# Reordering the prologue of a fused conditional residual kernel: late fetches, N1A ahead of Q A, R gathers in a row

**Trace summary.** One profiled execution on the slowest core, in us unless ns is written; L12 is line 12 of the kernel. 1 busy time (PEld: TensorE's weight loads), 2 busy tenths in 40 slices (PEclk: granted clock), 3 DMA queues, 4 the chain that ended last, 5 costly groups with the idle time before them and its releaser, 6 DMA issues.

```text
span 344.3 us, 7616 instructions
## 1 busy us (share of the span) xinstructions
PE 335.5 (97%) x1587; PEld 269.8 (78%) x1587; DVE 253.5 (74%) x501; ACT 229.7 (67%) x636; POOL 188.0 (55%) x284
## 2 busy tenths in 40 slices
PE   7899998999999999999999999999999999999995
PEld 7845556878888888888888888888888888888884
DVE  2689989977777777777777777676777777777644
ACT  1149746767777777777686867676767777766640
POOL 1207898746656565655555556565455645565420
PEclk9999999999999999999999999999999999999999
DMA  7996692999889878888998797979898889886532
GB/s 190 413 406 165 147 323 79 245 312 296 240 255 240 251 241 253 254 242 229 248 250 255 232 263 233 255 238 251 241 241 268 224 252 243 240 246 200 182 124 93
DMA packets 53523, 82.30 MB, mean 239 GB/s; under 512 B 22513, under 2 KB 23026, under 8 KB 52866
## 3 DMA queue, kind: packets, MB, share of 16 engines
q1 hardware_dynamic: 47904, 62.81, 62.2%
q0 software_dynamic: 5296, 18.91, 17.9%
q10 hardware_dynamic: 306, 0.39, 0.5%
HBM read 62.16 MB, written 19.92 MB: 238 GB/s over the span
## 4 chain that ended last, share of the span: by engine, by line
PE 81%; DVE 7%; DMA 7%; issue 1%; SPq 1%; ACT 1%; ACTq 1%; POOL 0%; DVEq 0%; POOLq 0%
PE bank L447 50%; PE bank L398 12%; PE bank L317 8%; PE bank L455 4%; PE bank L454 4%; DMA n_sb<-w3t 3%; DMA w_rows<-w,small_sb 3%; PE bank L380 2%; DVE u_table L627 2%; DVE x_hl L627 1%; DVE n L627 1%; DVE w_b L627 1%; DVE s_sb L732 1%; DVE l_hl L627 0%; DVE l_sb L756 0%
## 5 line engine op out<-in xcount | busy, mean ns | idle before, releaser
L447 PE MATMUL bank<-n,x_hl 128*128 128x512 f32 x768 | 189.6, 396 | 0.0
L447 PEld LDWEIGHTS bank<-n,x_hl 128*128 128x128 f32 x768 | 140.2, 189 | 28.5
L949 POOL TENSOR_TENSOR zs<-zw 128x128 f32<-128x128 f32 x64 | 45.0, 703 | 106.9 <-DVE zw L773 106.8
L783 DVE SCALAR_TENSOR_TENSOR out_sb<-s_sb,beta_cols,bank 128x512 f32<-128x512 f32 x63 | 46.9, 747 | 59.4 <-issue 41.6
L926 POOL DMA_INDIRECT r_sb<-r_table,r_at x64 | 66.9, 1046 | 9.8 <-issue 2.6
L398 PE MATMUL bank<-g_hl,l_hl 128*128 128x512 f32 x189 | 53.7, 393 | 0.0
L627 DVE TENSOR_TENSOR x_hl<-x_f,x_hl 128x512 fp32r<-128x512 f32 x64 | 51.1, 798 | 2.0 <-ACT x_hl L516 0.8
L499 ACT CAST w_b<-w_table 128x64 fp32r x128 | 24.4, 243 | 41.5 <-issue 41.5
L529 ACT CAST g_hl<-bank 128x512 fp32r<-128x512 f32 x64 | 37.2, 582 | 17.3 <-PE bank L455 17.0
L493 ACT CAST u_sb<-u_table 128x256 fp32r x128 | 45.4, 403 | 2.0 <-issue 1.7
L627 DVE TENSOR_TENSOR g_hl<-bank,g_hl 128x512 fp32r<-128x512 f32 (+1 forms) x65 | 43.8, 676 | 2.4 <-ACT g_hl L529 2.3
(11 more groups left out here) (119 smaller groups left out, 299.2 us busy)
## 6 DMA issues: line engine op xcount, KB each, us to landing
x_f<-xt SPq DMA_DIRECT2D x64, 256.0 KB, 3.7
s_sb<-sum_batch SPq DMA_DIRECT2D x128, 128.0 KB, 3.8
out<-out_sb SPq DMA_DIRECT2D x63, 256.0 KB, 4.5
w_f<-w_batch SPq DMA_DIRECT2D x32, 128.0 KB
w_batch<-w_rows SPq DMA_DIRECT2D x1, 1792.0 KB, 8.5
u_table<-wpt SPq DMA_DIRECT2D x2, 512.0 KB, 6.1
wbase_sb<-wbase SPq DMA_DIRECT2D x1, 1024.0 KB, 9.1
n_sb<-w3t SPq DMA_DIRECT2D x1, 1024.0 KB, 11.5
```

The costliest lines, as they stand in the source:

```text
L447: nc.tensor.matmul(g_ps[even][:, :], x_hl[j][:, k, xp, :], n13[:, k, np_, :], start=(k == 0 and xp == 0 and np_ == 0), stop=False)
L783: nc.vector.scalar_tensor_tensor(out_sb[slot], s_sb[slot][:, :], beta_cols[:, bass.ds(t, 1)], out_ps[even][:, :], ALU.mult, ALU.add).then_ ...
L949: nc.gpsimd.tensor_tensor(zs[even][:, :], zw[even][:, 0:128], zw[even][:, 128:256], ALU.add).then_inc(zs_ready, 1)
```

**Starting point.**

| what | value |
|---|---|
| median of 3 runs | 345.45 us (345.32 to 346.59) |
| the profiled execution, its own time | 346.24 us |
| its span | 344.3 us |
| TensorE (PE) busy | 335.5 us, 97% |
| VectorE (DVE) busy | 253.5 us, 74% |
| ScalarE (ACT) busy | 229.7 us, 67% |
| GpSimd (POOL) busy | 188.0 us, 55% |
| granted TensorE clock | 1.00 |

**Computes.**

```python
x = x + einsum('bct,bcd->bdt', x, W0[subjects]) + bias[subjects][:, :, None]
x = x + x @ W_base.T + (((x @ Wt.T) @ A1[e].T) @ B1[e].T) @ Wp.T * scale1[e]
x = x + einsum('bct,bcd->bdt', x, W2[conditions])
x = x + x @ W3.T + ((x @ A3[a].T) @ B3[a].T) * scale3[a]
```

**Patch.** SyncE fetches bmt after wt, fetches x of pairs 1 to 3 only after the first group's W2, and stores the low half of the R table after the first part of W2. ScalarE issues the fetches of the adapter indices and W0 only once wpt has landed. TensorE runs N1A ahead of Q A, and the picked coupling after the column sums of n13 instead of ahead of the channel products. VectorE adds the diagonal of n3 ahead of the wait for Q A, the N1A sum ahead of the index rows, I to W2 ahead of the low halves of R, and in pair 0 the low part of z of pair 1 ahead of the splits of W2 and L; the picks of the bias come behind z. ScalarE splits W2 of group 1 and z of pair 1 earlier. GpSimd issues the four R gathers in a row ahead of bias chunks 2 and 3.

```diff
--- before.py
+++ after.py
@@ -237,9 +237,9 @@
             sp.dma_start(a3t_sb, a3t).then_inc(loaded["a3t"], 16)
             sp.dma_start(wbase_sb[:], wbase).then_inc(loaded["wbase"], 16)
             sp.dma_start(n3_sb[:], w3t).then_inc(loaded["w3t"], 16)
-            sp.dma_start(q3_sb, bmt).then_inc(loaded["bmt"], 16)
             sp.dma_start(a1t_sb, a1t).then_inc(loaded["a1t"], 16)
             sp.dma_start(wt_sb, wt).then_inc(loaded["wt"], 16)
+            sp.dma_start(q3_sb, bmt).then_inc(loaded["bmt"], 16)
 
             def fetch_x(t, j):
                 sp.dma_start(x_f[j][:, :, :].rearrange("p k n -> p (k n)"),
@@ -262,15 +262,16 @@
                 sp.dma_start(r_table[RANKS * hl:RANKS * hl + E1 * RK, :], qn_part.bitcast(f32)).then_inc(table_stored, 16)
                 sp.dma_start(r_table[RANKS * hl + E1 * RK:RANKS * hl + RANKS, :], q3_part.bitcast(f32)).then_inc(table_stored, 16)
 
-            for j in range(GP):
-                fetch_x(j, j)
+            fetch_x(0, 0)
             store_r_table(0, r_hi_ready, qn_hi, q3_hi)
-            store_r_table(1, r_lo_ready, qn_lo, q3_lo)
             sp.wait_ge(w2_plus_i, 1)
             sp.dma_start(w2_batch[0:FIRST, :], w2_rows[0:FIRST, :]).then_inc(w2_first_stored, 16)
+            store_r_table(1, r_lo_ready, qn_lo, q3_lo)
             sp.wait_ge(w2_first_stored, 16)
             for h in range(2):
                 fetch_w2(h, h)
+            for j in range(1, GP):
+                fetch_x(j, j)
             for t in range(GP, GP + 2):
                 sp.wait_ge(x_ready, t - GP + 1)
                 fetch_x(t, t - GP)
@@ -340,12 +341,12 @@
                 return q_sb[:, k, :, :].rearrange("p a b -> p (a b)")
 
             pe.wait_ge(loaded["a3t"], 16)
-            pe.wait_ge(q_ready, KT)
-            accumulate(bank[5][:, 0:128], both_q, lambda k: a3t_sb[:, k, :]).then_inc(qat_done, 1)
             pe.wait_ge(loaded["wbase"], 16)
             for m in range(KT):
                 last = accumulate(bank[4][:, cols(m)], lambda k: wbase_sb[:, k, cols(m)], lambda k: a3t_sb[:, k, :])
             last.then_inc(pg_done, 1)
+            pe.wait_ge(q_ready, KT)
+            accumulate(bank[5][:, 0:128], both_q, lambda k: a3t_sb[:, k, :]).then_inc(qat_done, 1)
             for k in range(KT):
                 pe.wait_ge(n3_ready, k + 1)
                 last = nc.tensor.matmul(bank[7][:, :], both_q(k), n3_sb[:, k, :], start=(k == 0), stop=(k == KT - 1))
@@ -426,6 +427,7 @@
                     pe.wait_ge(n13_ready, k + 1)
                     for part in range(2):
                         nc.tensor.matmul(bank[7][:, :], ones_r[:, :], n13[:, k, part, :], start=(k == 0 and part == 0), stop=False)
+                picked_coupling()
                 nc.tensor.matmul(bank[7][:, :], pick_e[0:64, :], qn_sb[0:64, :], start=False, stop=False)
                 pe.wait_ge(pick_a_ready, 1)
                 nc.tensor.matmul(bank[7][:, :], pick_a[:, :], q3_sb, start=False, stop=True).then_inc(sum_done, 1)
@@ -447,7 +449,6 @@
                             nc.tensor.matmul(g_ps[even][:, :], x_hl[j][:, k, xp, :], n13[:, k, np_, :],
                                              start=(k == 0 and xp == 0 and np_ == 0), stop=False)
                     if isinstance(h, int) and t == 0:
-                        picked_coupling()
                         channel_products(0, 0, 1)
                     need(pe, r_loaded[parity * GP + j], 16 * group_use(h, parity))
                     need(pe, z_ready, t + 1)
@@ -475,9 +476,6 @@
         @block.scalar
         def _(act):
             act.dma_start(subj_i[:, :], subjects).then_inc(loaded["subjects"], 16)
-            for copy in range(2):
-                act.dma_start(w0_f[64 * copy:64 * copy + 64, :, :], w0t).then_inc(loaded["w0"], 16)
-            act.dma_start(adapters_sb[:, :, :], adapters.to_broadcast([128, 2, B])).then_inc(loaded["adapters"], 16)
 
             def load_subjects(h, j):
                 return nc.values_load_multi_w_load_instructions(
@@ -535,6 +533,10 @@
 
             act.wait_ge(ones_ready, 1)
             nc.scalar.copy(ones_r[:, :], ones[:, :]).then_inc(ones_r_ready, 1)
+            act.wait_ge(wpt_loaded[1], 16)
+            act.dma_start(adapters_sb[:, :, :], adapters.to_broadcast([128, 2, B])).then_inc(loaded["adapters"], 16)
+            for copy in range(2):
+                act.dma_start(w0_f[64 * copy:64 * copy + 64, :, :], w0t).then_inc(loaded["w0"], 16)
             act.wait_ge(loaded["subjects"], 16)
             first_subjects = [load_subjects(0, j) for j in range(GP)]
             second_subjects = [load_subjects(1, j) for j in range(GP)]
@@ -597,22 +599,25 @@
                     even = j % 2
                     if not isinstance(h, int) or t >= 1:
                         g_high(t - 1, 1 - even)
-                    z_high(t, even)
+                    if not isinstance(h, int) or t != 1:
+                        z_high(t, even)
                     if j < GP - 1 or before_end(h, 1):
                         z_swap(t + 1, 1 - even)
                     if j < 1 or before_end(h, 1):
                         x_high(t + 3, (j + 3) % GP, h + 1 if j < 1 else h + 2)
+                    if isinstance(h, int) and t == 0:
+                        w2_high(1, 1)
                     if j < 2 or before_end(h, 1):
                         gather_u(load_combos(t + 2), t + 2, even)
+                    if isinstance(h, int) and t == 0:
+                        z_high(1, 1)
+                        l_high(0, 0)
+                        act.wait_ge(sum_done, 1)
+                        nc.scalar.copy(sum_f, bank[7][:, :]).then_inc(sum_ready, 1)
                     if before_end(h, 2):
                         if j == 0:
                             need(act, l_done, 2 * (h + 1))
                         pair_w0(load_subjects(h + 2, j), parity, j)
-                    if isinstance(h, int) and t == 0:
-                        w2_high(1, 1)
-                        l_high(0, 0)
-                        act.wait_ge(sum_done, 1)
-                        nc.scalar.copy(sum_f, bank[7][:, :]).then_inc(sum_ready, 1)
                     if j == 2 and before_end(h, 1):
                         l_high(h + 1, 1 - parity)
                     if j == 3 and before_end(h, 2):
@@ -659,6 +664,10 @@
                     scale1_sb[:, :].rearrange("p (o e i) -> p o e i", o=1, i=1).to_broadcast([128, 2, E1, RK]), ALU.mult
                 ).then_inc(q_ready, 1)
 
+            dve.wait_ge(loaded["w3t"], 16)
+            for k in range(KT):
+                diag = slice(128 * k, 128 * k + 128)
+                nc.vector.tensor_tensor(n3_sb[:, k, diag], n3_sb[:, k, diag], ident[:, :], ALU.add).then_inc(n3_ready, 1)
             dve.wait_ge(qat_done, 1)
             for half in range(2):
                 rows = slice(64 * half, 64 * half + 64)
@@ -668,6 +677,9 @@
                     ALU.mult).then_inc(qa_ready, 1)
             nc.vector.tensor_copy(qat_sb[:, :], bank[5][0:64, 0:128]).then_inc(qat_ready, 1)
 
+            dve.wait_ge(pg_done, 1)
+            nc.vector.tensor_tensor(pg_f[:, :, E1 * RK:], bank[4][:, :].rearrange("p (m r) -> p m r", m=KT), a3t_sb, ALU.add
+                                    ).then_inc(pg_f_ready, 1)
             dve.wait_ge(loaded["adapters"], 16)
             nc.vector.scalar_tensor_tensor(combo_sb[:, :], adapters_sb[0:1, 1, :], float(E1), adapters_sb[0:1, 0, :],
                                            ALU.mult, ALU.add).then_inc(combo_ready, 1)
@@ -678,10 +690,6 @@
                     rows = slice(64 * hl + RB * b, 64 * hl + RB * b + RB)
                     nc.vector.tensor_scalar(r_of_a[rows, :], a_by_pair[rows, :, b], r_row[rows, 1:2], r_row[rows, 0:1],
                                             ALU.mult, ALU.add).then_inc(r_row_ready, 1)
-            dve.wait_ge(loaded["w3t"], 16)
-            for k in range(KT):
-                diag = slice(128 * k, 128 * k + 128)
-                nc.vector.tensor_tensor(n3_sb[:, k, diag], n3_sb[:, k, diag], ident[:, :], ALU.add).then_inc(n3_ready, 1)
             dve.wait_ge(r_row_ready, 11)
             for hl in range(2):
                 for b in range(2):
@@ -690,9 +698,6 @@
                                                    ALU.mult, ALU.add).then_inc(r_rows_ready, 1)
             nc.vector.tensor_scalar(own_a[:, :], adapters_sb[:, 1, :], place_f[:, 0:1], None, ALU.is_equal).then_inc(own_a_ready, 1)
 
-            dve.wait_ge(pg_done, 1)
-            nc.vector.tensor_tensor(pg_f[:, :, E1 * RK:], bank[4][:, :].rearrange("p (m r) -> p m r", m=KT), a3t_sb, ALU.add
-                                    ).then_inc(pg_f_ready, 1)
             dve.wait_ge(loaded["bmt"], 16)
             nc.vector.tensor_scalar(q3_sb, q3_sb, scale3_sb, None, ALU.mult).then_inc(q3_ready, 1)
             for k in range(KT):
@@ -715,13 +720,13 @@
             minus_hi(w0_table[64:128, :, :], w0_f[64:128, :, :], w0_table[64:128, :, :]).then_inc(w0_table_ready, 1)
```

(38 more changed lines are left out.)

**After the run.** Run time went up by 0.75%.

| | kernel before | kernel after |
|---|---|---|
| median time of 6 runs | 345.58 us (345.30 to 346.59) | 348.11 us (347.57 to 349.36) |
| the profiled execution, its own time | 346.24 us | 347.57 us |
| its span | 344.3 us | 345.5 us |
| TensorE busy | 335.5 us | 334.0 us |

The ratio after to before is 1.0075, with a 95% interval of 1.0053 to 1.0097: the change makes the kernel slower by 2.5 us in the medians. The profiled execution of the changed kernel is the shortest of its six, while that of the kernel before is 0.7 us longer than its median. So the spans of the two traces differ by 1.2 us only, about half of the loss in the medians.

The account below looks back on a forecast made before the run. The prediction took TensorE to bound the kernel, nearly always busy from 8 us on, so only its few pauses could move. Its sum was 345.45 + 2.5 - 1.4 = 346.5 us, range 344.8 to 348.2.

Parts of the forecast that it names:

- the likeliest case: Whole kernel: time within 0.5% of the kernel before, chance 0.60; faster by over 0.5% had 0.07.
- the early loss of 2.5 us: N1 N3 products 1 to 3, which started at 29.47 us, wait for the first U sum ending at 32.0; TensorE loses 2.5 us.
- the later gain of 1.4: Group 0: TensorE's 1.2 us wait for z_lo goes, and 0.2 us more of small pauses.
- Q A late releases VectorE's queue late: Start: Q A ends at 17.1 us instead of 12.5; VectorE's work shifts by 4.6 us, less 0.97 for n3's diagonal.
- the rival: Start: wbase lands by 11.0 us, loss 1.2, later pauses gain up to 1.7, giving 344.7 us; no separate chance given.
- such a slowdown: U table subtractions: R gathers in a row keep GpSimd's sums off them, but TensorE does not then wait for these; no size.
- A gain of 1.4 us in the first pairs: Group 0: z_lo and low copies no longer queue behind picks and L split, removing 1.2 us of waits and 0.2 of pauses.
- The waits for z_lo in pairs 0 and 1: Group 0: the 1.2 us in which TensorE waited for z_lo should go.

Follow-up runs that it names:

- late fetches alone: Kernel before with W0 and indices issued once wpt landed, bmt behind wt, x of pairs 1 to 3 behind the first group's W2: 349.36 us, ratio 1.0090.

**Why the prediction was right on the sign and too small on the size.**

The prediction was 346.5 us, in a range of 344.8 to 348.2, with slower by over 0.5% at 0.33. Measured were 348.11 us against 345.58, a ratio of 1.0075 (1.0053 to 1.0097). The time is in the range, near its upper end; the likeliest case, no change beyond 0.5%, was not what came. Between the two traces the span grew by 1.2 us, close to the forecast 1.1, and that is luck: the early loss of 2.5 us was 1.5, and the later gain of 1.4 was 0.3, so two errors of about 1 us cancelled. The medians moved by 2.5 us, and nothing in the prediction stands for the rest of that.

**The main cause.** The loss comes from two of the moves together: Q A, on which VectorE's in-order queue waits first, is now computed behind N1A, and bmt, on which the same queue waits next, is fetched behind the 1 MB of wt. Both make this queue reach the first U sum late, and TensorE's products N1 N3 wait for that sum. In the changed kernel bmt alone moved back ahead of wt gave 346.90 us (ratio 1.0036, 1.0013 to 1.0059), though in its trace the products N1 N3 still started at 31.01 us. Q A alone moved back ahead of N1A gave 347.03 us (1.0069, 1.0033 to 1.0104): VectorE then stood 1.65 us for bmt, TensorE still waited 1.31 us for the U sum, and the products started at 29.91. Both moved back gave 345.71 us, a ratio of 0.9997 (0.9974 to 1.0019), and a start at 28.67 instead of 30.96: all of the loss is gone. That interval lies clear of the changed kernel's 1.0053 to 1.0097, while those of the single moves overlap it; so the joint cause is shown, and the share of each is not.

**Q A late releases VectorE's queue late: right, with terms off that partly cancelled.** The prediction let wbase land at 12.3 us, Q A end at 17.1 and the first U sum end at 32.0, so that TensorE lost 2.5 us. wbase landed at 10.7. That the 0.4 MB of W0 and indices were gone from the first microseconds fits: in seven traces with them moved back wbase landed at 10.2 to 10.8 us, against 12.8 in the kernel before, but in an eighth, with the late fetches alone, at 12.2. VectorE took up Q A at 15.57 and the first U sum ended at 30.9. TensorE waited 1.31 us and started the N1 N3 products at 30.96 instead of 29.47, so it lost 1.5 us there. This is nearly the early half of the rival that the prediction named, wbase by 11.0 us and a loss of 1.2; the rival's gain of up to 1.7 us behind it did not come. The way from the low part of P A to the end of the U sum was put at 3.2 us and was 3.9, mainly as one subtraction took 1.53 instead of 0.68 us: I + W2, now ahead of it, had let GpSimd start its bias product beside it. With the low halves of R subtracted first again it took 0.68 us. The prediction had seen such a slowdown for the U table only. By the Trainium skill (SBUF — State Buffer, Who interferes with whom) a VectorE instruction with two inputs in SBUF contends with a GpSimd instruction that reads SBUF, because its second input comes through a read interface that the two engines share. The traces agree: the four U table subtractions took 4.63 us with GpSimd's sums between the gathers and 2.48 with the gathers in a row.

**bmt behind wt: the step that was missing.** The prediction named the move of W0 and the indices, but gave bmt no term. bmt landed at 20.8 us in the traced execution after the change, against 16.2 before, 0.1 us ahead of the point where VectorE used it; so a later landing holds VectorE's queue. That it does land later in some executions was seen in the changed kernel with only the order in pair 0 put back: there, in an execution of 350.59 us where bmt landed at 25.3, VectorE stood 4.67 us for bmt and TensorE 2.66 us for the diagonal of W_base that stands behind it, the granted clock fell to 0.76 (a part of the time at 1.2 instead of 2.4 GHz), and a product took 5.30 instead of 3.60 us. No such execution of the changed kernel itself was traced, so that its median lies above its traced 347.57 us for this reason is an inference from the 1.2 us by which the median with the earlier bmt is lower. Against it stands that with the earlier bmt three of twelve executions still took 348.87 to 349.89 us, so bmt is not the only source of long ones. By the Trainium skill (DMA: Bandwidth & Descriptors, Queues, rings and completion order) the descriptors of one engine's ring are taken in order on each DMA engine; by that rule bmt comes behind wt. The order of the landings (wt at 19.5, bmt at 20.8) agrees. In the kernel before, bmt behind wt alone cost only 0.15% (ratio 1.0015, 1.0001 to 1.0029): a wait of 1.58 us moved the U sum by 0.38 and the products N1 N3 not at all, as slack stood behind it.

**A gain of 1.4 us in the first pairs: failed.** The waits for z_lo in pairs 0 and 1 went as foretold. But the split of W2 for group 1, now behind the coupled pick and the low part of z, ended at 53.07 us instead of 51.61, beside GpSimd's sums (2.23 instead of 1.50 us); TensorE waited 1.10 us ahead of the channel products, 0.75 us for the next ones (0.30 before), and 0.73 us in pair 4 for a z_lo that stood in VectorE's queue behind a wait of 1.10 us for the load of the bias sum. With the start of the N1 N3 products 1.5 us late and the end of the span 1.2 us late, the kernel gave back 0.3 us in between. That is within what the traces vary by: from the start of these products to the end of the span lay 314.8 us before, 314.5 after the change, and 313.3 to 315.1 in seven of the eight other kernels. The pauses moved rather than went away.

**The late x and the late indices: not priced.** ScalarE waited 0.90 us for x of pair 1, without cost to TensorE here. Late fetches alone on the kernel before took 349.36 us (ratio 1.0090, 1.0048 to 1.0131), with 2.23 us of ScalarE and 1.77 us of TensorE waiting for x in the trace, and before that 1.90 us of VectorE for the indices and 1.55 us of TensorE behind it. The changed kernel bears the late x because W2 is stored before the low halves of R: with Q A and bmt put back and that order undone too it took 351.97 us.

**What stays open.** What the new order in pair 0 is worth by itself: the changed kernel with it undone gave 347.69 us, ratio 1.0046 (1.0007 to 1.0086), which overlaps the changed kernel's interval, but four of its eight executions took 345.82 to 346.80 us, less than any of the changed kernel. What each of Q A and bmt costs by itself, and what makes single executions several microseconds longer than the shortest of the same kernel, stays open too. W0 was moved only together with other fetches.

**What to carry to other kernels.**

When a fetch is moved back in a queue, find the first instruction that waits for it and what stands behind that instruction in its engine's in-order queue: the 256 KB of bmt held the diagonal of W_base for 4.67 us in one execution, and through it TensorE, though neither reads bmt. Two late inputs of one queue can hide each other, so undo them one at a time and together before giving either the blame: bmt moved back left the start of TensorE's products at 31.0 us, Q A moved back brought it from 31.0 to 29.9, and both to 28.7. And count where slack lies: the same move of bmt cost 0.15% where VectorE had idle time behind it.

**What the runs showed of the hardware beyond the expected.**

Kernels that differ only in the order of their instructions differ in how far their executions spread: the kernel before kept within 345.26 and 347.91 us in 23 runs and within 345.33 and 347.03 in 29 more, while the changed kernel with bmt fetched early again ranged from 345.70 to 349.89 in 12, and late fetches alone on the kernel before gave 346.36 to 351.44 in 10. One landing was seen to differ by 5 us: bmt behind wt, issued at 5.8 us, landed at 20.8 in one trace and, issued at 5.2, at 25.3 in another. Around a pause of TensorE of 2.7 us the granted clock was 0.72 to 0.85 in the stretch of 4 us with the end of the pause and in the next one, in two different kernels, and the products there took about half as long again or more (5.30 for 3.60 us, 2.76 for 1.46 us), so that the pause cost more than its own length. One of the two had stood 1.74 us for wt some 4 us earlier as well. Pauses of 1.3 us in the changed kernel and of 2.04 us in the one with the low halves of R first left the clock at 1.00.
